# Retention heads of a decoder: plain transposes with added parts for y, centred value weights, and a later turn back and gate

## The chip, the cores and the metric

The kernel runs on all 8 cores of one Trainium2 chip. Each core computes one half of the rows of one of the four batch entries for its output, and all cores run the same program. The metric is the device time of the slowest core in microseconds (us), as the median of several runs. The profile shows one execution, on the slowest of its cores. Engines are named as the profile does: PE is TensorE, DVE is VectorE, ACT is ScalarE, POOL is GpSimd, SP is SyncE, which only issues DMAs here.

## The reference, cut to what matters

```python
# two layers, each on x of 512 rows x 512 columns per batch entry
xn  = layer_norm(x, ln_gamma, ln_beta)
q, k, v = xn @ Wq[i], xn @ Wk[i], xn @ Wv[i]         # 8 heads of 64 columns
scores  = einsum('bnhd,bmhd->bhnm', q, k) * D        # D: causal mask times decay per head
y       = einsum('bhnm,bmhd->bnhd', scores, v)
mu, var = mean and variance of y over the 64 columns of a head
y       = (y - mu) * rsqrt(var + EPS) * gn_gamma[i] + gn_beta[i]
ret     = (silu(xn @ Wg[i]) * y) @ Wo[i] + x
rn      = layer_norm(ret, ln_gamma, ln_beta)
x       = gelu(rn @ W1[i] + b1[i]) @ W2[i] + b2[i] + ret
```

An outer layer norm and residual surround these two layers. After them come a SmoothQuant int8 product of two stages and an MLP with a router; the change renames semaphores there and does nothing else.

The mean `mu` is linear in `v`: if from each row of a head's 64 columns of `Wv` the mean of those columns is taken away, each row of `v`, and so each row of `y`, has a mean of zero over the head.

## The kernel before

**Tiles and stages.** A chunk is two heads (128 columns) of the attention part, or a quarter of the FFN's hidden columns. There are four chunks per stage and two halves of 256 rows. `ITEMS` lists the eight items (chunk, half) of a stage in the order (0,0) (1,0) (0,1) (1,1) (2,0) (3,0) (2,1) (3,1); `i` is the item in its stage and `n` the attention item over both layers. Every engine runs its own list of instructions in the order in which the code writes them, and semaphores alone join the lists. So an engine that waits holds back all that stands behind it in its list. SP's list issues the loads of weights, a chunk ahead, into the two buffers of `raw_in` and `raw_out`.

**Precision.** A product in float32 is made of three products of two parts: `hi` (a rounded copy) and `low` (what is left of it). `split_product` issues hi x hi, hi x low, low x hi as lines L202, L203, L204 (L203 to L205 after the change). ScalarE makes the high parts, VectorE the low ones by `low` (L1083), and GpSimd takes half of the weights' split (L1630, L1659). A chunk's raw weights in `raw_in` are 2048 columns: the first 1024 are split by GpSimd, the last 1024 (`WSPLIT` onwards) by ScalarE and VectorE (`split_in`). The value weights, 512 columns, are the first of these last 1024.

**An attention item on PE.** Key and value product by rows (`kv_rows`, 24 products of 256 columns), query product (`role` 0), values of the item before (`values(n-1)`), key turn (`key_turn`), the output product of item n-2 (`attn_out`, first row tile), the sum turn of item n-1 (`sum_turn`), the second row tile of the output product, the scores of this item (`scores`, L394), in the first half the key state, the gate product (`role` 3), and at the end the turn back of item n-1 (`turn_back`, L444).

**The y chain of an item.** `values` leaves y transposed, as a high and a low part stacked in 128 partitions for each of the two heads, in bank 4. ScalarE copies it (`y_copy`, `y_parts`). `sum_turn` then multiplies it by `centre_stacked`, two stacked 64x64 identities less 1/64, which turns it to rows, adds the parts and takes the head's mean away, in one product:

```python
mm = pe.matmul(bank[5][:, at_:at_ + HEAD], yT[:, r, t * P:(t + 1) * P], centre[:, :], start=True, stop=True)
```

This is a product in plain float32 (L437). ScalarE squares the result (`y_square`, L891), VectorE sums the squares (`y_sum`, L1191) and adds EPS (L1193), GpSimd takes the power (L1634), VectorE scales (`y_scale`, L1199), PE turns back (`turn_back`, L444), ScalarE applies gamma and beta (`y_affine`), VectorE multiplies by the gate's silu (`gate`, L1205), ScalarE makes the high part (`gated_hi`, L879), VectorE the low one (`gated_low`), and `attn_out` uses both. All of it but `attn_out` runs in the item behind the one that made the values.

**Around it.** VectorE also takes the low parts of queries, keys and values, multiplies the scores by the mask (L1224), takes the low part of the masked scores of the first head; GpSimd takes that of the second (`diag_low_pool`, L1665). At the end of item 2 of layer 0 VectorE casts the identity to bf16 (L1314). At the borders of stages there are layer norms: `norm_stats` (statistics, L1109 to L1117), GpSimd's power, `norm_rows` (L1122), PE's `ln_turn` (L330), ScalarE's affine (L865) and `ln_split` (L1139, L1083) into `x_turned`. The first half's layer norm runs in the last item of the stage before, the second half's in item 1. `var_eps` is the op at L1117, `in_var_eps` that of the outer layer norm, L1163.

## Time and profile before

| | before |
|---|---|
| median of three runs | 525.63 us (525.57 to 573.52) |
| the profiled execution's own time | 525.25 us |
| its span, slowest core | 523.5 us (cores 521.6 to 523.5) |
| PE busy | 498.4 us (95%) |
| DVE busy | 363.4 us (69%) |
| ACT busy | 207.2 us (40%) |
| POOL busy | 240.8 us (46%) |

Attention items of layer 0 begin (first product of `kv_rows`) at 14.67, 27.60, 39.95, 51.00, 61.85, 73.18, 84.07 and 94.47 us, the FFN at 109.11; layer 1 begins at 202.09 and the quantizer's turn at 385.00.

How to read it: "busy" is the share of the span in which an engine has an instruction under way; matmuls are pipelined, so a PE that is busy is not at its peak, and what a product costs its successors is read from the distance of starts. In a timeline, the brackets at a row's end give the idle time ahead of it on its engine and the instruction that ended the idle time. In the chain of work (part 4) each step goes back to what released it.

### The profile page before, as it was taken

To read this page: it belongs to the slowest core of one execution; us is meant where nothing else is said; L and a number is where in the kernel's file an instruction comes from. 1 tells how busy PE (TensorE), PEld (TensorE's weight loads), DVE (VectorE), ACT (ScalarE), POOL (GpSimd) and SP (SyncE) were. 2 spreads that over 40 slices of the span, in tenths; PEclk is the share of its full clock that TensorE was granted. 3 is DMA by queue.
4 is the path that set the end of the run, shared out by engine and by line. 5 is a ranking of instruction groups with operands and counts; after the bars stand their busy time and mean duration, and the time that the engine had idled before them with its cause. 6 is when DMAs were issued, how large, how long until landed. Compare 5 with 4: busy or idle time off the path is not lost.

```text
span 523.5 us, 8806 instructions; the slowest of 8 cores (521.6 to 523.5 us)
## 1 busy us (share of the span) xinstructions
PE 498.4 (95%) x3511; PEld 439.1 (84%) x3514; DVE 363.4 (69%) x579; ACT 207.2 (40%) x395; POOL 240.8 (46%) x178
## 2 busy tenths in 40 slices
PE   7799999999999999999999899999999888999997
PEld 3688999888999988989999899899985545999986
DVE  5757766768666166767666786577487985699883
ACT  3245455473333133454544645143421541352320
POOL 1522753673453264226725732652553701574751
PEclk9999999999999999999999999999999999999999
DMA  8503202525223020013107284204023000063521
GB/s 219 211 1 101 102 1 64 179 83 158 84 82 100 21 80 1 1 41 99 65 0 241 78 274 153 100 4 159 1 82 120 1 1 1 1 233 130 185 98 40
DMA packets 10344, 47.07 MB, mean 90 GB/s; under 512 B 1728, under 2 KB 2112, under 8 KB 5952
## 3 DMA queue, kind: packets, MB, share of 16 engines
q1 hardware_dynamic: 10016, 46.42, 26.6%
q8 instruction: 28, 0.46, 0.3%
q10 hardware_dynamic: 288, 0.09, 0.1%
q14 instruction: 12, 0.10, 0.1%
HBM read 45.99 MB, written 0.52 MB: 89 GB/s over the span
## 4 chain that ended last, share of the span: by engine, by line
PE 72%; DVE 9%; POOL 7%; issue 7%; ACT 3%; DMA 1%; SPq 0%; POOLq 0%; ACTq 0%; DVEq 0%
PE bank L202 21%; PE bank L204 20%; PE bank L203 20%; PE bank L437 2%; PE bank L394 2%; POOL ffn_hidden L1630 1%; DMA resid<-x_rows_dram 1%; POOL w_in L1659 1%; PE bank L421 1%; POOL w_in L1650 1%; POOL y_rstd L1634 1%; PE bank L444 1%; PE bank L381 1%; PE bank L794 1%; POOL rstd L1639 1%
## 5 line engine op out<-in xcount | busy, mean ns | idle before, releaser
L202 PE MATMUL bank<-x_turned,w_in 128*128 128x256 f32 x528 | 152.1, 288 | 0.4 <-issue 0.4
L204 PE MATMUL bank<-x_turned,w_in 128*128 128x256 f32 x528 | 149.8, 284 | 0.0
L203 PE MATMUL bank<-x_turned,w_in 128*128 128x256 f32 x528 | 149.8, 284 | 0.0
L202 PEld LDWEIGHTS bank<-x_turned,w_in 128*128 128x128 f32 x528 | 101.5, 192 | 3.6 <-DVE w_in L1083 1.0
L203 PEld LDWEIGHTS bank<-x_turned,w_in 128*128 128x128 f32 x528 | 101.6, 192 | 0.7
L1630 POOL TENSOR_TENSOR ffn_hidden<-hidden,one 128x512 fp32r<-128x512 f32 x41 | 49.8, 1217 | 113.1 <-ACT hidden L969 77.4
L204 PEld LDWEIGHTS bank<-x_turned,w_in 128*128 128x128 f32 x528 | 101.6, 192 | 0.0
L1083 DVE TENSOR_TENSOR ffn_hidden<-hidden,ffn_hidden 128x512 fp32r<-128x512 f32 x41 | 55.5, 1362 | 47.7 <-POOL ffn_hidden L1630 47.7
L202 PE MATMUL bank<-w_out,ffn_hidden 128*128 128x512 f32 x164 | 64.8, 395 | 0.0
L203 PE MATMUL bank<-w_out,ffn_hidden 128*128 128x512 f32 x164 | 64.1, 391 | 0.0
L204 PE MATMUL bank<-w_out,ffn_hidden 128*128 128x512 f32 x164 | 63.9, 390 | 0.0
L1659 POOL TENSOR_TENSOR w_in<-raw_in,w_in 128x1024 fp32r<-128x1024 f32 x24 | 62.5, 2603 | 1.9
L969 ACT ACTIVATE hidden<-bank,params 128x256 f32<-128x256 f32 x64 | 30.2, 474 | 71.3 <-PE bank L204 71.2
L1630 POOL TENSOR_TENSOR w_in<-raw_in,one 128x1024 fp32r<-128x1024 f32 x24 | 45.9, 1912 | 11.8 <-DMA raw_in<-wa_attn_dram 8.6
L1083 DVE TENSOR_TENSOR w_in<-raw_in,w_in 128x1024 fp32r<-128x1024 f32 x24 | 45.0, 1880 | 1.1 <-ACT w_in L849 0.8
L855 ACT ACTIVATE w_out<-raw_out 128x1024 fp32r<-128x1024 f32 (+2 forms) x25 | 30.0, 1199 | 25.5 <-PE bank L204 25.5
L1083 DVE TENSOR_TENSOR w_out<-raw_out,w_out 128x1024 fp32r<-128x1024 f32 (+2 forms) x27 | 37.6, 1391 | 1.9 <-ACT w_out L855 1.8
L202 PE MATMUL bank<-w_in,x_turned 128*128 128x256 f32 x128 | 37.6, 293 | 1.0 <-DVE x_turned L1083 0.7
L204 PEld LDWEIGHTS bank<-w_out,ffn_hidden 128*128 128x128 f32 x164 | 30.8, 188 | 6.7
L203 PE MATMUL bank<-w_in,x_turned 128*128 128x256 f32 x128 | 36.1, 282 | 0.0
L204 PE MATMUL bank<-w_in,x_turned 128*128 128x256 f32 x128 | 36.1, 282 | 0.0
L202 PEld LDWEIGHTS bank<-w_out,ffn_hidden 128*128 128x128 f32 x164 | 30.9, 188 | 6.1 <-issue 0.4
(234 smaller groups left out, 915.7 us busy)
## 6 DMA issues: line engine op xcount, KB each, us to landing
raw_in<-wa_mlp_dram SPq DMA_DIRECT2D x9, 1024.0 KB, 7.6
raw_in<-wa_attn_dram SPq DMA_DIRECT2D x8, 1024.0 KB, 7.3
raw_in<-wa_ffn_dram SPq DMA_DIRECT2D x8, 1024.0 KB, 9.6
raw_out<-wb_ffn_dram SPq DMA_DIRECT2D x8, 1024.0 KB, 6.8
raw_out<-wb_mlp_dram SPq DMA_DIRECT2D x9, 512.0 KB, 4.9
raw_out<-wb_attn_dram SPq DMA_DIRECT2D x8, 256.0 KB, 3.9
quant_area_attn<-quant_w_dram SPq DMA_DIRECT2D x1, 1024.0 KB, 6.7
quant_area_attn<-x_rows_dram SPq DMA_DIRECT2D x1, 1024.0 KB, 11.9
```

The source lines that it names most:

```text
L202: pe.matmul(out_, wh, vh, start=start, stop=False)
L203: pe.matmul(out_, wh, vl, start=False, stop=False)
L204: return pe.matmul(out_, wl, vh, start=False, stop=stop)
L381: mm = pe.matmul(bank[4][:, 0:4 * HEAD], kR[:, part, t, :], v, start=(t, part) == (0, 0), stop=(t, part) == (HT - 1, 1))
L394: mm = pe.matmul(bank[2 + r][:, j * HALF:HALF + j * P], kT[rows, n % 2, kp, keys], qT[rows, n % 2, qp, rest], start=(kp, qp) == (0, 0), st ...
L421: mm = pe.matmul(o[:, rest], vH[:, n % 2, t, r, :, :].rearrange("p s n -> p (s n)"), S_diag[:, r, 0, cols], start=t == 0 and h == 0, stop= ...
L437: mm = pe.matmul(bank[5][:, at_:at_ + HEAD], yT[:, r, t * P:(t + 1) * P], centre[:, :], start=True, stop=True)
L855: act.activation(WB[:, g % 2, 0, 0:n], rawB[:, g % 2, 0:n], ACT.Copy).then_inc(s["wb_hi"], 1)
L969: act.activation(hid[:, ft, :], bank[ft][:, 0:HALF], ACT.Gelu_apprx_tanh, bias=b1[:, l * CHUNKS + c, ft:ft + 1]).then_inc(s["f_gelu"], 1)
L1083: return dve.tensor_tensor(dst, full, f(hi), ALU.subtract)
L1630: return pool.tensor_tensor(hi, full, one[:, 0:1].to_broadcast([P, n]), ALU.mult)
L1659: pool.tensor_tensor(WA[:, g % 2, 1, 0:WSPLIT], rawA[:, g % 2, 0:WSPLIT], f(WA[:, g % 2, 0, 0:WSPLIT]), ALU.subtract).then_inc(s["wa_lo_fi ...
```

## The change

**y is turned by plain transposes.** `sum_turn` issues four 128x128 transposes (by `ident`) in place of the four float32 products; the high and low part of a head now lie side by side, 512 columns in bank 5. A new VectorE operation adds them:

```diff
+            def y_add(n):
+                dve.wait_ge(s["a_summed"], n + 1)
+                if n:
+                    dve.wait_ge(s["a_turned"], n)
+                dve.tensor_reduce(y_both, y_turned[:, :, :, :].rearrange("p j s n -> p j n s"), AX.X, ALU.add).then_inc(s["y_added"], 1)
```

It writes `y_rows` in SBUF. `y_square` and `y_scale` read `y_rows` in place of bank 5; `y_scale` works in place.

**The value weights are centred.** The mean is taken away from the value weights in `raw_in`, before they are split, in two VectorE operations:

```diff
+            def centre_values(g, step):
...
+                v = rawA[:, g % 2, WSPLIT:WSPLIT + KT * P].rearrange("p (j n) -> p j n", n=HEAD)
+                if step == 0:
...
+                    dve.tensor_reduce(value_sums[:, :], v, AX.X, ALU.add).then_inc(s["v_centred"], 1)
+                else:
...
+                    dve.scalar_tensor_tensor(out=v, in0=value_sums[:, :].unsqueeze(2).to_broadcast([P, KT * 2, HEAD]), scalar=-1.0 / HEAD,
+                                             in1=v, op0=ALU.mult, op1=ALU.add).then_inc(s["v_centred"], 1)
```

Both steps stand, per chunk: ahead of the first weight split at the start (chunk 0 of layer 0), around the key's low part in item 0 (chunk 1), at the end of items 2 and 3 of both layers (chunks 2 and 3), and in FFN items 5 and 6 of layer 0 (chunks 0 and 1 of layer 1). ScalarE's high part of these weights waits for it. `centre_stacked`, its VectorE operation and one of six small DMAs at the start are gone.

**Turn back and gate move.** In items 2 to 6:

```diff
-                kv_rows(g, h, i in (0, 2))
+                kv_rows(g, h, i in (0, 2), n - 2 if 2 <= i < NI - 1 else -1)
...
-                if i >= 1:
+                if i == NI - 2:
                     turn_back(n - 1)
```

`kv_rows` issues the turn back of item n-2 after its first row tile. ScalarE's `y_affine` moves to the start of the item and `gated_hi` behind the copy of the keys; VectorE's `gate` moves to the start and `gated_low` behind the decayed values. Item 6 keeps turn back, affine and gate of item 5 at its own end. Item 6's own y is turned back inside the first head of the FFN, behind that head's second contraction tile, with affine and gate at the start of the FFN's item 0.

**Border orders.** In the FFN's item 0, `sum_turn(n)`, `attn_out(n-1)` and `turn_back(n)` each stand one head later (heads 1, 2, 3 in place of 0, 1, 2), and `attn_out(n)` one head later in item 1; ScalarE's weight splits and VectorE's order follow. In attention item 7 the op `var_eps` of the next layer norm moves behind the key's low part (`norm_eps`). In the last FFN item VectorE's `split_in` moves from the item's start to behind the norm's rows, and in layer 0 `ln_split` moves ahead of the second of the two low parts of the hidden rows. At the start of layer 1 GpSimd waits for the first `ln_low` of the layer before it splits weights. In the router four semaphores become one with counts 1 to 4.

**What stands where.** PE in item 2 of layer 0, before, from the key turn to the second row tile of the output product (bank 5 holds y by rows):

```order
L365 MATMUL bank0<-ident,k_rows 128x128 x2
L202 MATMUL bank6<-w_out,y_gated_parts 128x512
L203 MATMUL bank6<-w_out,y_gated_parts 128x512
L204 MATMUL bank6<-w_out,y_gated_parts 128x512
L437 MATMUL bank5<-centre_stacked,y_parts 128x64 x4
L202 MATMUL bank7<-w_out,y_gated_parts 128x512
L203 MATMUL bank7<-w_out,y_gated_parts 128x512
L204 MATMUL bank7<-w_out,y_gated_parts 128x512
```

The same place now:

```order
L371 MATMUL bank0<-ident,k_rows 128x128 x2
L203 MATMUL bank6<-w_out,y_gated_parts 128x512
L204 MATMUL bank6<-w_out,y_gated_parts 128x512
L205 MATMUL bank6<-w_out,y_gated_parts 128x512
L441 MATMUL bank5<-ident,y_parts 128x128 x4
L203 MATMUL bank7<-w_out,y_gated_parts 128x512
L204 MATMUL bank7<-w_out,y_gated_parts 128x512
L205 MATMUL bank7<-w_out,y_gated_parts 128x512
```

The four rows of the sum turn have become four transposes at the same place; the turn back is no longer at the item's end. PE at the border of items 2 and 3 of layer 0, before, from the last gate product to item 3's first key and value products:

```order
L202 MATMUL bank1<-x_turned,w_in 128x256
L203 MATMUL bank1<-x_turned,w_in 128x256
L204 MATMUL bank1<-x_turned,w_in 128x256
L444 MATMUL bank5<-ident,y_rows 128x128 x2
L202 MATMUL bank0<-w_in,x_turned 128x256
L203 MATMUL bank0<-w_in,x_turned 128x256
L204 MATMUL bank0<-w_in,x_turned 128x256
```

PE now, in item 3, from the end of the first row tile of the key and value product to the second:

```order
L203 MATMUL bank0<-w_in,x_turned 128x256
L204 MATMUL bank0<-w_in,x_turned 128x256
L205 MATMUL bank0<-w_in,x_turned 128x256
L448 MATMUL bank5<-ident,y_rows 128x128 x2
L203 MATMUL bank0<-w_in,x_turned 128x256
L204 MATMUL bank0<-w_in,x_turned 128x256
L205 MATMUL bank0<-w_in,x_turned 128x256
```

The turn back moved behind twelve products of the next item. VectorE at the end of item 3 and the start of item 4 of layer 0, before, from the masks on (`w_in<-raw_in,w_in` is the low part of the weights, `attn_work<-bank1` that of the queries, `v_decayed_rows` the first work of item 4):

```order
L1217 TENSOR_TENSOR resid<-resid,bank7 128x512
L1224 TENSOR_TENSOR bank2<-bank2,causal 128x384
L1199 TENSOR_TENSOR y_rows<-bank5,y_rstd 128x256
L1224 TENSOR_TENSOR masked_scores_49<-bank3,causal 128x384
L1083 TENSOR_TENSOR attn_work<-bank2,attn_work 128x384
L1205 TENSOR_TENSOR bank5<-bank5,gate_silu 128x256
L1083 TENSOR_TENSOR y_gated_parts<-bank5,y_gated_parts 128x256
L1245 TENSOR_TENSOR v_decayed_rows<-bank0,decays 128x256
L1083 TENSOR_TENSOR attn_work<-bank1,attn_work 128x256
L1083 TENSOR_TENSOR w_in<-raw_in,w_in 128x1024
```

VectorE at the same place now:

```order
L1262 TENSOR_TENSOR resid<-resid,bank7 128x512
L1269 TENSOR_TENSOR bank2<-bank2,causal 128x384
L1244 TENSOR_TENSOR y_rows<-y_rows,y_rstd 128x256
L1269 TENSOR_TENSOR masked_scores_49<-bank3,causal 128x384
L1097 TENSOR_TENSOR attn_work<-bank2,attn_work 128x384
L1170 TENSOR_REDUCE value_column_sums<-raw_in 128x8
L1173 SCALAR_TENSOR_TENSOR raw_in<-value_column_sums,raw_in 128x512
L1250 TENSOR_TENSOR bank5<-bank5,gate_silu 128x256
L1292 TENSOR_TENSOR v_decayed_rows<-bank0,decays 128x256
L1097 TENSOR_TENSOR y_gated_parts<-bank5,y_gated_parts 128x256
L1097 TENSOR_TENSOR attn_work<-bank1,attn_work 128x256
L1097 TENSOR_TENSOR w_in<-raw_in,w_in 128x1024
```

Two centring rows stand ahead of the gate, which is now that of item 2 and part of item 4; its low part stands behind the decayed values. VectorE in FFN item 7 of layer 0 and the start of layer 1, before (`ffn_hidden<-hidden` are the low parts of hidden rows, `x_rows` the norm's rows, `x_turned<-x_affine` the layer norm's split):

```order
L1217 TENSOR_TENSOR resid<-resid,bank 128x512 x2
L1083 TENSOR_TENSOR w_in<-raw_in,w_in 128x1024
L1109 BN_STATS stats<-resid 128x6 x2
L1113 BN_AGGR mean_var<-stats 128x2 x2
L1117 TENSOR_SCALAR var_eps<-mean_var 128x2
L1122 TENSOR_SCALAR x_rows<-resid,mean_var,rstd 128x512 x2
L1083 TENSOR_TENSOR ffn_hidden<-hidden,ffn_hidden 128x512 x2
L1139 CAST x_turned<-x_affine 128x2x256
L1083 TENSOR_TENSOR x_turned<-x_affine,x_turned 128x2x256
L1139 CAST x_turned<-x_affine 128x2x256
L1083 TENSOR_TENSOR x_turned<-x_affine,x_turned 128x2x256
```

VectorE at the same place now:

```order
L1262 TENSOR_TENSOR resid<-resid,bank 128x512 x2
L1128 BN_STATS stats<-resid 128x6 x2
L1132 BN_AGGR mean_var<-stats 128x2 x2
L1122 TENSOR_SCALAR var_eps<-mean_var 128x2
L1141 TENSOR_SCALAR x_rows<-resid,mean_var,rstd 128x512 x2
L1097 TENSOR_TENSOR w_in<-raw_in,w_in 128x1024
L1097 TENSOR_TENSOR ffn_hidden<-hidden,ffn_hidden 128x512
L1158 CAST x_turned<-x_affine 128x2x256
L1097 TENSOR_TENSOR x_turned<-x_affine,x_turned 128x2x256
L1158 CAST x_turned<-x_affine 128x2x256
L1097 TENSOR_TENSOR x_turned<-x_affine,x_turned 128x2x256
L1097 TENSOR_TENSOR ffn_hidden<-hidden,ffn_hidden 128x512
```

The weights' low part moved behind the norm's rows, and the layer norm's split stands between the two low parts of hidden rows.

## Rows read from the trace of the kernel before

**Rows 1.** The page: its span, PE's busy line, the chain's shares by engine.

```profile
span 523.5 us, 8806 instructions; the slowest of 8 cores (521.6 to 523.5 us)
PE 498.4 (95%) x3511; PEld 439.1 (84%) x3514; DVE 363.4 (69%) x579; ACT 207.2 (40%) x395; POOL 240.8 (46%) x178
PE 72%; DVE 9%; POOL 7%; issue 7%; ACT 3%; DMA 1%; SPq 0%; POOLq 0%; ACTq 0%; DVEq 0%
```

**Rows 2.** Windows: length, busy of PE, PEld, DVE, ACT, POOL, clock, DMA.

```profile
25.00:30.00 5.00, 5.00 (x35) 5.00 (x35) 2.18 (x6) 1.49 (x4) 0.90 (x2) 0.75 0.00 0
51.00:61.85 10.85, 10.85 (x94) 10.15 (x92) 9.17 (x17) 5.38 (x12) 7.94 (x5) 1.00 0.18 51
94.47:109.11 14.64, 13.31 (x114) 12.72 (x112) 11.85 (x25) 7.85 (x18) 11.21 (x8) 1.00 0.38 124
```

**Rows 3.** Waits of PE by group: total us, number, the longest.

```profile
PE bank L394 <- DVE attn_work L1083: 4.2, 3, 2.6
PE bank L444 <- DVE y_rows L1199: 3.2, 4, 1.2
```

**Rows 4.** PE's timeline (start us, us, operation) at item 3's sum turn, a layer norm's turn.

```profile
57.65 1.01 PE L437 MATMUL bank<-centre_stacked,y_parts 128*128 128x64 f32 x8
58.48 0.47 PE L202 MATMUL bank<-w_out,y_gated_parts 128*128 128x512 f32 x1
...
128.77 1.03 PE L330 MATMUL bank<-ident,x_rows 128*128 128x128 f32 x8
129.56 0.48 PE L202 MATMUL bank<-w_out,ffn_hidden 128*128 128x512 f32 x1
```

**Rows 5.** Groups by line and form: busy us, mean ns of one, idle before.

```profile
L330 PE MATMUL bank<-ident,x_rows 128*128 128x128 f32 x56 | 7.3, 274 | 0.4 <-DVE x_rows L1122 0.4
...
L891 ACT ACTIVATE y_squares<-bank 128x256 f32<-128x256 f32 x16 | 6.2, 386 | 6.3 <-PE bank L437 6.3
...
L1442 DVE TENSOR_REDUCE quant_scales<-bank 128x1 f32<-128x512 f32 x4 | 2.5, 674 | 0.0
...
L1518 DVE SCALAR_TENSOR_TENSOR quant_area_attn<-bank,quant_scales,hidden 128x512 f32<-128x512 f32 x2 | 1.5, 746 | 0.8 <-PE bank L739 0.8
```

**Rows 6.** Timeline of item 3 of layer 0: POOL, DVE, and PE's scores.

```profile
51.93 1.02 POOL L1665 TENSOR_TENSOR attn_work<-masked_scores,attn_work 128x384 fp32r<-128x384 f32 x1 [1.97 <-ACT attn_work L926]
52.91 1.89 POOL L1630 TENSOR_TENSOR w_in<-raw_in,one 128x1024 fp32r<-128x1024 f32 x1
54.88 2.39 POOL L1659 TENSOR_TENSOR w_in<-raw_in,w_in 128x1024 fp32r<-128x1024 f32 x1
...
53.20 0.42 DVE L1083 TENSOR_TENSOR y_gated_parts<-bank,y_gated_parts 128x256 fp32r<-128x256 f32 x1 [0.45 <-ACT y_gated_parts L879]
53.54 1.34 DVE L1314 CAST ident_bf<-ident 128x128 bf16<-128x128 f32 x1
...
56.34 2.02 DVE L1083 TENSOR_TENSOR w_in<-raw_in,w_in 128x1024 fp32r<-128x1024 f32 x1
...
59.35 0.91 PE L394 MATMUL bank<-attn_work 64*128 64x256 f32 x12
```

**Rows 7.** Timeline of the start: PE's first product, DVE's op for the outer norm.

```profile
14.67 0.36 PE L202 MATMUL bank<-w_in,x_turned 128*128 128x256 f32 x1
...
20.35 1.85 DVE L1163 TENSOR_SCALAR in_var_eps<-mean_var 128x2 f32<-128x2 f32 x1
```

**Rows 8.** Timeline of item 7 of layer 0: DVE's eps op and PE's scores.

```profile
101.34 0.63 DVE L1117 TENSOR_SCALAR var_eps<-mean_var 128x2 f32<-128x2 f32 x1
...
102.78 0.39 PE L394 MATMUL bank<-attn_work 64*128 64x256 f32 x2 [0.81 <-DVE attn_work L1083]
```

**Rows 9.** Timeline of FFN item 7 of layer 0 and layer 1's first product.

```profile
189.30 1.27 DVE L1083 TENSOR_TENSOR w_in<-raw_in,w_in 128x1024 fp32r<-128x1024 f32 x1
...
194.83 0.33 PE L330 MATMUL bank<-ident,x_rows 128*128 128x128 f32 x1 [0.42 <-DVE x_rows L1122]
...
202.09 0.36 PE L202 MATMUL bank<-w_in,x_turned 128*128 128x256 f32 x1 [0.69 <-DVE x_turned L1083]
```

**Rows 10.** Timeline of PE at the quantizer's first turn.

```profile
385.00 0.30 PE L620 MATMUL bank<-ident,quant_area_attn 128*128 128x128 f32 x1 [0.95 <-DVE quant_area_attn L1122]
```

139 lines of the change are left out of this document (90 added, 49 removed).

## The prediction, made before the change was run

> **What bounds the kernel now.** The profiled execution took 525.25 us, 523.5 of it inside the slowest core's span; the median of the three runs is 525.63, 0.4 more. The sum below is made against 525.25. I read the page first [rows 1]: TensorE is busy 95% of the span and makes 72% of the chain that ended last, VectorE 9%. So time can come from TensorE's own work or from its few waits, and any work given to another engine costs only where TensorE comes to wait for it. Next the windows, cut at the starts of the attention items [rows 2]: in item 3 of layer 0 TensorE has no idle time at all and VectorE is busy 9.17 of 10.85 us; in item 7, before the FFN, TensorE idles 14.64 - 13.31 = 1.33 us. Then the waits of TensorE [rows 3]: score products wait for VectorE's low parts (2.6 of the 4.2 us are the first item's), turn back waits 3.2 us in four places, which lie at items 1 and 7 of the two layers. Last the timelines of the places that the change touches [rows 4, 6 to 10].
>
> **The change, part by part.**
>
> *Sum turn, 16 times.* The four float32 products appear as eight records of 64 columns; from the first start to the next product's start they hold TensorE 58.48 - 57.65 = 0.83 us [rows 4]. Plain transposes of the same 128x128 shape stand in the layer norm's turn: eight in 129.56 - 128.77 = 0.79 us, 0.10 each, so four cost 0.40. The saving is 0.43 per item. It counts in full in items 2 to 5 of both layers, where TensorE never waits: 8 x 0.43 = -3.4 us. In item 6 the turn back stays at the item's end while its input comes later (next part): I take 0.25 of 0.43, twice, -0.5. In items 1 and 7 TensorE waits for something else behind it, so it is worth nothing there by itself.
>
> A rule speaks against this part. The Trainium skill, "TensorE: Matmul & The Clock Gate", Part 4 on the PE-mode transpose, gives some 275 ns for a 128x128 transpose in a kernel; four would be an estimated 1.1 us, and the whole change of the sum turn a loss instead of a gain. This case's trace reports 274 ns as the mean of one [rows 5], but eight that follow one another start 0.10 us apart [rows 4], and starts are what the next product sees.
>
> *Parts added by VectorE, 16 times.* y_add reduces 512 PSUM elements to 256: 0.67 us by the 512-element PSUM reduction of the same engine [rows 5]. It also opens a gap: VectorE now waits for ScalarE's square of what it just wrote, some 0.5 us (estimate: the square's 0.39 us [rows 5] and a hand-over). So the y chain and the masks behind it come about 1.1 us later. The scale's result is wanted later as well: turn back goes from the end of an item to the middle of the next item's key and value product, twelve products in, at the window's mean of 10.85 / 94 = 0.115 us some 1.4 us on [rows 2]. That covers it in items 1 to 5. What is queued behind is the gate; it moves past the first VectorE work of the next item, and its output is wanted only by the output product after values and key turn, some 50 products or 5.8 us into the item: hidden.
>
> *Centring.* Eight times per program (a chunk each) a 512-element reduction, 0.67, and a 512-element scalar_tensor_tensor, 0.75 [rows 5]: 1.42 us. For layer 1's first two chunks this lies in FFN items with idle VectorE time and costs nothing (without that cover 1.4 each). For chunks 2 and 3 it stands at the end of items 2 and 3, ahead of the gate, and there the price is a meeting with GpSimd. This is item 3 before [rows 6]: GpSimd's diagonal low part, then its two halves of the weight split, 51.93 to 57.27, back to back. VectorE's own split at 56.34 has two SBUF inputs and takes 2.02 us instead of 1.27 [rows 9], that is, it gets going only when GpSimd's op ends; the cast at 53.54 likewise ends with GpSimd's op at 54.8. The new scalar_tensor_tensor is such an op too. It waits for the diagonal low part, itself later by 0.7 behind VectorE's masks and output split, and then holds GpSimd back for 0.65. So GpSimd's last half ends near 57.27 + 1.3 = 58.6, VectorE's split at 59.8, the key's low part at 60.2. TensorE wants its scores at 59.35 - 0.43 for item 2's sum turn and about 0.15 more within item 3, 58.8: a stall of 1.4 us. In layer 0 the bf16 identity's cast stands between centring and gate and loses one GpSimd op more; I estimate 2.3. Item 4 starts with VectorE behind by that much and has the same split, centring and GpSimd load: 2.1 in each layer. The upper bound is 2.3 + 1.4 + 2 x 2.1 = 7.9. The lower: item 3 has 10.85 - 9.17 = 1.7 us of idle VectorE time for 0.67 + 1.42 = 2.1, an overflow of 0.4, four times 1.6. I take 5.5, nearer the upper end, since the row at 56.34 shows the meeting happening already.
>
> The Trainium skill, "SBUF — State Buffer", Who interferes with whom, says a VectorE instruction with two SBUF inputs and a GpSimd one that reads SBUF exclude each other, and that a tensor_reduce never contends. By it, as by those rows, the sum has 5.5 here; with independent ports it would have 1.6.
>
> *Start.* First centring stands ahead of the first weight split: TensorE's first product [rows 7] moves from 14.67 by up to 1.42. But TensorE then waits 2.6 us for the first scores [rows 3], and on that path stands a var_eps op of 1.85 us that ran beside GpSimd's split [rows 7]; begun later, it is short. I take +0.4, between 0 and 1.4. One small DMA less on SyncE's queue: nothing, the weights behind it land before they are wanted.
>
> *Item 7 into the FFN.* The eps op (0.63) moves behind the key's low part, on which the scores wait 0.81 [rows 8]: scores 0.5 earlier. Turn back and attention outputs move one head later, which ends TensorE's waits for the gate. Against that the square now waits for y_add, and ScalarE's affine for the FFN's layer norm is queued behind the square: the FFN's first head still ends on that chain. Net -0.45 per layer, -0.9, between 0 and the 1.33 idle of [rows 2] twice.
>
> *FFN to layer 1.* The split (1.27 at 189.30) moves behind the layer norm's rows, ending the 0.42 wait at 194.83, and the layer norm's split goes ahead of the second low part, and GpSimd's weight split waits for it: the first product at 202.09 no longer waits 0.69 [rows 9]. Together 1.1 by idle time; starts are held up more than the modelled idle shows, so -1.5, between 0 and -1.9.
>
> *Last FFN item.* The same move of the split ends the wait of 0.95 before the quantizer's turn [rows 10], and all behind it is one chain: -1.0. Renaming four router semaphores costs nothing: the same four waits.
>
> Sum: -3.4 - 0.5 + 5.5 + 0.4 - 0.9 - 1.5 - 1.0 = -1.4, so 525.25 - 1.4 = 523.9 us.
>
> **The rivals.**
>
> A. *VectorE's new work fits.* If the meetings with GpSimd fall out well, the stalls are 1.6 or less: 525.25 - 6.9 + 1.6 = 520.0, and with none 518.4. With the whole of both borders gained (-2.7 and -1.9) 516.2. For: between its ops VectorE idles in every item. Against: the two ops of VectorE that end with GpSimd's [rows 6]. Chance 0.31, of which 0.08 lies beyond 2%: from 25 to 30 us the granted clock was 0.75 on this core [rows 2], part of it at the lower level of 1.2 GHz, the cores' spans go from 521.6 to 523.5 [rows 1], and a start without that dip would give some 1.9 more.
>
> B. *The other side: centring falls behind a whole half of GpSimd's split.* If the scalar_tensor_tensor comes after the 1.89 us op at 52.91 has started, gate, ScalarE's split and key low part are all that much later: 4 x 1.9 = 7.6 on top of the upper bound's 7.9 instead of 5.5: 523.9 + 2.4 + 7.6 = 533.9. It decides from the point where VectorE's reduction ends after GpSimd's diagonal low part does. For: before the change VectorE reaches the low part of the gate, at this place, at 53.20 and GpSimd leaves the diagonal one at 52.91 [rows 6], 0.3 apart. Against: VectorE reaches centring before GpSimd in item 2. Chance 0.14, with one item in two so hit some 529; 0.03 beyond 2%.
>
> C. *The borders don't move.* If the layer norm chains bound the starts of FFN and layer anyway, -2.4 is gone: 526.3. Chance 0.11.
>
> D. *Transposes cost their reported duration.* Four of 0.274 us [rows 5] are 1.10 against 0.83, 16 x 0.27 = +4.3 in place of -3.9: 532.1. Against it the starts 0.10 apart speak [rows 4], and clearly. Chance 0.02. The rule of the Trainium skill's Part 4 above would be this rival.
>
> **How the numbers follow.** The forecast, stalls of 4 to 7.9 with borders near my values, is 522.4 to 526.3 with chance 0.42. The range 515 to 530 adds all of A but its far end, C and half of B, and leaves out about 2 in 10. A measurement of this kernel tells 2% from no change: 515.1 and 536.1. Faster 0.08 (A's end), slower 0.03 (B's end), the rest 0.89.
>
> **What would show it.** Right: the four transposes hold TensorE 0.4 us between starts; in items 3 and 4 of both layers TensorE waits 1 to 2 us for VectorE's low part before scores (or for ScalarE's y copy before sum turn), and the weight split on VectorE starts after a GpSimd op's end; the waits before the quantizer's turn and the first product of layer 1 are gone. Wrong: items 3 and 4 without such waits and a time under 520 (A); the scalar_tensor_tensor of centring with over 2 us and a time near 530 (B); TensorE still waiting at 202 (C).

## The result and the profile after

The changed kernel takes 528.24 us (median of four runs, 527.90 to 528.32) against 525.60 us: a ratio of 1.0051, 95% interval 1.0038 to 1.0065. The forecast was 523.9, a gain of 1.4; the kernel became slower, though the time lies within the range of 515 to 530. A time in this document is the median over all executions of a kernel; a ratio and its interval leave out those in which the cores of one die show a lower clock and a longer time. The page of the profiled execution, its span, PE's busy line and the chain's shares:

```profile
span 526.5 us, 8735 instructions; the slowest of 8 cores (523.0 to 526.5 us)
...
PE 493.4 (94%) x3450; PEld 432.5 (82%) x3450; DVE 380.2 (72%) x610; ACT 209.4 (40%) x395; POOL 246.9 (47%) x178
...
PE 64%; DVE 16%; issue 7%; POOL 6%; ACT 5%; DMA 2%; SPq 0%; POOLq 0%; DVEq 0%; ACTq 0%
```

Against [rows 1], PE has 5.0 us less work and a span 3.0 us longer: it is idle for 8 us more. VectorE has 16.8 us more work, and its share of the chain went from 9% to 16%.

Where the time went is read from the starts of PE's products. An item's length is the distance from its first key and value product to the next item's; stretch E runs from item 7's start to the first output product of the FFN (so item 7, FFN item 0 and the heads of FFN item 1), stretch F from there to the next item's output product. Medians over the eight cores, both layers added:

| stretch | forecast, us | measured, us |
|---|---|---|
| start and item 0 of layer 0 | +0.4 | -0.2 |
| items 1 and 2, at the full clock | -0.9 | -1.0 |
| a second stretch at the lower clock, in item 2 | none | +1.3 on 7 of 8 cores |
| items 3 and 4 (stalls less sum turn) | +3.8 | +4.1 |
| item 5 | -0.9 | -1.0 |
| item 6 | -0.5 | +0.3 |
| stretch E | -0.9 | -0.9 |
| stretch F | none | +1.8 |
| FFN's end to layer 1, with its item 0 | -1.5 | -1.9 |
| last FFN item | -1.0 | -0.4 |

The forecast's column sums to -1.5, its -1.4 up to rounding, the other to +2.1, by which the median of the cores' spans grew as well (522.8 to 525.0). The measured +2.6 is that of the slowest core, and on that core the start and item 0 took 27.60 us before and 28.28 now; in the changed kernel the cores differ by over 2 us there (25.7 to 28.3).

**The parts themselves.** Groups by line and form (busy us, mean ns of one, idle before):

```profile
L1230 DVE TENSOR_REDUCE y_rows<-bank 128x256 f32<-128x512 f32 x16 | 11.0, 685 | 3.4 <-PE bank L441 3.2
...
L441 PE MATMUL bank<-ident,y_parts 128*128 128x128 f32 x64 | 9.9, 278 | 0.9 <-ACT y_parts L896 0.8
...
L1173 DVE SCALAR_TENSOR_TENSOR raw_in<-value_column_sums,raw_in 128x512 f32<-128x512 f32 x8 | 6.6, 820 | 0.2
...
L1170 DVE TENSOR_REDUCE value_column_sums<-raw_in 128x8 f32<-128x512 f32 x8 | 5.4, 679 | 0.9 <-DMA raw_in<-wa_attn_dram 0.8
```

PE's timeline (start us, us) at the sum turn in item 4 of layer 0:

```profile
71.28 0.66 PE L441 MATMUL bank<-ident,y_parts 128*128 128x128 f32 x4
71.69 0.47 PE L203 MATMUL bank<-w_out,y_gated_parts 128*128 128x512 f32 x1
```

The four transposes hold PE 71.69 - 71.28 = 0.41 us, the addition takes 0.685, the centring 0.68 and 0.82: the forecast's 0.40, 0.67, 0.67 and 0.75. The reported 278 ns of a transpose is, as before, not what it costs the next product: four hold PE for 0.41 us.

**Items 3 and 4 of layer 0.** Timeline of DVE, POOL and PE; item 3 starts at 52.44, item 4 at 64.20:

```profile
54.99 0.80 DVE L1173 SCALAR_TENSOR_TENSOR raw_in<-value_column_sums,raw_in 128x512 f32<-128x512 f32 x1
55.70 1.91 DVE L1367 CAST ident_bf<-ident 128x128 bf16<-128x128 f32 x1
...
55.19 2.34 POOL L1689 TENSOR_TENSOR w_in<-raw_in,one 128x1024 fp32r<-128x1024 f32 x1
...
60.56 0.66 PE L441 MATMUL bank<-ident,y_parts 128*128 128x128 f32 x4 [0.65 <-ACT y_parts L896]
...
66.58 1.01 POOL L1724 TENSOR_TENSOR attn_work<-masked_scores,attn_work 128x384 fp32r<-128x384 f32 x1 [1.57 <-ACT attn_work L937]
67.56 2.34 POOL L1689 TENSOR_TENSOR w_in<-raw_in,one 128x1024 fp32r<-128x1024 f32 x1
69.98 2.39 POOL L1718 TENSOR_TENSOR w_in<-raw_in,w_in 128x1024 fp32r<-128x1024 f32 x1
...
70.50 2.95 DVE L1097 TENSOR_TENSOR w_in<-raw_in,w_in 128x1024 fp32r<-128x1024 f32 x1
...
73.93 0.91 PE L400 MATMUL bank<-attn_work 64*128 64x256 f32 x12 [1.30 <-DVE attn_work L1097]
```

As forecast, the cast ends with GpSimd's op (57.61 and 57.53), GpSimd's first half takes 2.34 us where it took 1.89 [rows 6], and VectorE's weight split takes 2.95 us, because GpSimd's second half began 0.5 us ahead of it. It ends 1.08 us after that half (73.45 and 72.37); in item 3 before [rows 6] it was 1.09. In item 3 PE waits 0.65 us for ScalarE's y copy ahead of the sum turn, in item 4 the scores wait 1.30. One thing went further than forecast: GpSimd's first op, put at 0.7 us later, starts 2.38 us into item 4, where before it started 0.93 into items 3 [rows 6] and 4.

**Item 2 of layer 0.** Timeline of DVE and PE:

```profile
38.15 0.42 DVE L1236 TENSOR_REDUCE y_square_sums<-y_squares 128x4 f32<-128x256 f32 x1 [1.52 <-ACT y_squares L900]
...
39.14 0.69 DVE L1097 TENSOR_TENSOR x_turned<-x_affine,x_turned 128x512 fp32r<-128x512 f32 x1
...
40.80 0.69 DVE L1097 TENSOR_TENSOR x_turned<-x_affine,x_turned 128x512 fp32r<-128x512 f32 x1
...
39.98 0.35 PE L203 MATMUL bank<-w_in,x_turned 128*128 128x256 f32 x1 [0.90 <-DVE x_turned L1097]
41.64 0.36 PE L203 MATMUL bank<-w_in,x_turned 128*128 128x256 f32 x1 [0.72 <-DVE x_turned L1097]
```

Windows of the same stretch (length, busy of PE, PEld, DVE, ACT, POOL, granted clock, DMA):

```profile
40.00:42.00 2.00, 1.28 (x9) 1.10 (x10) 1.96 (x5) 0.00 (x0) 0.00 (x0) 0.99 0.00 0
42.00:44.00 2.00, 2.00 (x11) 2.00 (x11) 1.63 (x5) 1.68 (x5) 0.32 (x1) 0.50 0.04 8
44.00:46.00 2.00, 2.00 (x14) 2.00 (x13) 1.78 (x3) 0.43 (x2) 0.69 (x1) 0.66 0.00 0
46.00:48.00 2.00, 2.00 (x20) 2.00 (x19) 1.10 (x3) 1.15 (x4) 0.00 (x0) 1.00 0.49 131
```

Item 1's turn back no longer waits, but item 2's products wait in its place, for the layer norm's split that stands behind the sum of the squares of y. After the two waits, 0.90 and 0.72 us, the clock went to 0.50, the 1.2 GHz level, and the item took 12.46 us instead of 11.17. On three cores this happened in layer 0, on four others in layer 1, on core 0 in neither, and core 0 has the shortest span, 523.0 us. The two waits stand in both layers on all eight cores.

**The borders.** PE's timeline at FFN item 1's layer norm, at layer 1's first product and at the quantizer's turn:

```profile
132.56 1.07 PE L334 MATMUL bank<-ident,x_rows 128*128 128x128 f32 x8 [0.75 <-DVE x_rows L1141]
...
204.42 0.28 PE L203 MATMUL bank<-w_in,x_turned 128*128 128x256 f32 x1
...
388.05 1.09 PE L626 MATMUL bank<-ident,quant_area_attn 128*128 128x128 f32 x8 [0.56 <-ACT hidden L982]
```

The wait of 0.69 ahead of layer 1 [rows 9] is gone. That ahead of the quantizer's turn shrank from 0.95 [rows 10] to 0.56 and has another cause: VectorE's rows come early enough, and PE waits for ScalarE's gelu of the last head (`hidden`, L982). And there is a new wait of 0.75 ahead of the layer norm's turn in FFN item 1.

### The profile page after: what moved, and what is told of

It is laid out like the page before. It is cut to its first block, busy times and chain, and to the rows that moved or that the text cites. A ratio compares the mean times of both kernels' runs of the same rounds, so it can differ in the third digit from the quotient of the medians.

```text
span 526.5 us, 8735 instructions; the slowest of 8 cores (523.0 to 526.5 us)
## 1 busy us (share of the span) xinstructions
PE 493.4 (94%) x3450; PEld 432.5 (82%) x3450; DVE 380.2 (72%) x610; ACT 209.4 (40%) x395; POOL 246.9 (47%) x178
## 4 chain that ended last, share of the span: by engine, by line
PE 64%; DVE 16%; issue 7%; POOL 6%; ACT 5%; DMA 2%; SPq 0%; POOLq 0%; DVEq 0%; ACTq 0%
PE bank L203 20%; PE bank L205 19%; PE bank L204 19%; POOL y_rstd L1693 2%; DMA raw_in<-wa_attn_dram 2%; DVE w_in L1097 1%; DVE x_rows L1141 1%; ACT w_in L858 1%; DVE y_rows L1230 1%; PE bank L400 1%; DVE attn_work L1097 1%; POOL w_in L1709 1%; POOL rstd L1698 1%; PE bank L387 1%; DVE y_rows L1244 1%
## 5 line engine op out<-in xcount | busy, mean ns | idle before, releaser
L1689 POOL TENSOR_TENSOR ffn_hidden<-hidden,one 128x512 fp32r<-128x512 f32 x41 | 52.9, 1294 | 108.9 <-ACT hidden L982 73.2
L982 ACT ACTIVATE hidden<-bank,params 128x256 f32<-128x256 f32 x64 | 30.2, 474 | 68.8 <-PE bank L205 68.7
L1689 POOL TENSOR_TENSOR w_in<-raw_in,one 128x1024 fp32r<-128x1024 f32 x24 | 48.1, 2004 | 16.6 <-DMA raw_in<-wa_attn_dram 11.3
L1097 DVE TENSOR_TENSOR w_in<-raw_in,w_in 128x1024 fp32r<-128x1024 f32 x24 | 46.3, 1929 | 3.5 <-ACT w_in L858 3.4
L203 PE MATMUL bank<-w_in,x_turned 128*128 128x256 f32 x128 | 38.3, 299 | 5.5 <-DVE x_turned L1097 5.4
L1097 DVE TENSOR_TENSOR w_out<-raw_out,w_out 128x1024 fp32r<-128x1024 f32 (+2 forms) x27 | 36.5, 1352 | 1.5 <-ACT w_out L864 1.4
L205 PE MATMUL bank<-w_in,x_turned 128*128 128x256 f32 x128 | 36.8, 288 | 0.0
L204 PE MATMUL bank<-w_in,x_turned 128*128 128x256 f32 x128 | 36.7, 287 | 0.0
L858 ACT ACTIVATE w_in<-raw_in 128x1024 fp32r<-128x1024 f32 x24 | 25.3, 1055 | 28.4 <-DMA raw_in<-wa_mlp_dram 20.3
L205 PEld LDWEIGHTS bank<-w_out,ffn_hidden 128*128 128x128 f32 x164 | 30.8, 188 | 6.7
```

Of the source, the lines that this page charges most:

```text
L203: pe.matmul(out_, wh, vh, start=start, stop=False)
L204: pe.matmul(out_, wh, vl, start=False, stop=False)
L205: return pe.matmul(out_, wl, vh, start=False, stop=stop)
L858: act.activation(WA[:, g % 2, 0, WSPLIT:2048], rawA[:, g % 2, WSPLIT:2048], ACT.Copy).then_inc(s["wa_hi_rest"], 1)
L982: act.activation(hid[:, ft, :], bank[ft][:, 0:HALF], ACT.Gelu_apprx_tanh, bias=b1[:, l * CHUNKS + c, ft:ft + 1]).then_inc(s["f_gelu"], 1)
L1097: return dve.tensor_tensor(dst, full, f(hi), ALU.subtract)
```

## The experiments

Each run's ratio is to the kernel before on the same chip (525.5 to 526.3 us). Item lengths are medians over the cores in the profiled execution, layer 0 / layer 1:

| | before | after | no centring | keys first | product | three orders | cast later |
|---|---|---|---|---|---|---|---|
| item 3 | 10.87 / 10.87 | 11.77 / 11.47 | 11.04 / 11.04 | 11.77 / 10.41 | 10.87 / 10.88 | 11.76 / 10.40 | 10.41 / 10.41 |
| item 4 | 11.35 / 11.35 | 12.63 / 12.71 | 12.25 / 12.26 | 13.36 / 13.43 | 11.35 / 11.35 | 11.97 / 12.03 | 12.02 / 12.03 |

"No centring", "keys first" and "product" are runs 1 to 3 below, "three orders" is run 11 and "cast later" run 14.

**1. Centring of chunks 2 and 3 left out.**

```diff
-                if i in (2, 3):
-                    centre_both(chunk_of(2 * l, i))
```

> The changed kernel without centring the value weights of chunks 2 and 3 (both layers), so y keeps its mean in those chunks' heads. Theory: the meeting of centring with GpSimd's weight split is what makes items 3 and 4 longer; they took 11.76, 12.66, 11.46 and 12.71 us against 10.85, 11.33, 10.88 and 11.35 before, and with 0.43 us saved per sum turn they should come to 10.4, 10.9, 10.4, 10.9: 6.0 us less, 522 to 523 us in all. Rival: the added reduction of y and the gap it opens on VectorE do it, centring is incidental: items 3 and 4 stay over 11 and 12 us, the time at 527 or more.

526.98 us, ratio 1.0017 (1.0006 to 1.0028). Items 3 and 4 get shorter by only 0.73 and 0.38 us in layer 0, 0.43 and 0.45 in layer 1, together 2.0 of the 6.0 us expected; they stay over 11 and 12 us, as the rival had it. The meeting in item 4 (timeline of DVE, POOL, PE) is there without centring:

```profile
66.32 3.29 DVE L1097 TENSOR_TENSOR w_in<-raw_in,w_in 128x1024 fp32r<-128x1024 f32 x1
...
66.14 2.39 POOL L1716 TENSOR_TENSOR w_in<-raw_in,w_in 128x1024 fp32r<-128x1024 f32 x1
...
70.09 0.91 PE L400 MATMUL bank<-attn_work 64*128 64x256 f32 x12 [1.23 <-DVE attn_work L1097]
```

VectorE's split starts 0.18 us after GpSimd's second half, takes 3.29 us where it took 1.27 [rows 9], and again ends 1.08 us after it. Counted with the 0.43 us that each sum turn should have saved, centring is a third of the loss in these items, 2.0 of 5.9.

**2. The keys' low part ahead of the weight split (items 3 and 4).**

```diff
-                if i in SPLIT_IN_AT and i < NI - 1 and i:
-                    split_in(chunk_of(2 * l, SPLIT_IN_AT[i]))
                 dve.wait_ge(s["k_hi"], n + 1)
                 low(kT[:, n % 2, 1, :], bank[0][:, 0:HALF], kT[:, n % 2, 0, :]).then_inc(s["k_low"], 1)
+                if i in SPLIT_IN_AT and i < NI - 1 and i:
+                    split_in(chunk_of(2 * l, SPLIT_IN_AT[i]))
```

> The changed kernel with VectorE's low part of the keys ahead of its part of the weight split in items 3 and 4. Theory: without centring item 4 still took 12.25 us, and there the split began 0.18 us after GpSimd's second half, took 3.29 us, and the keys' low part, hence the scores, stood behind it; so the order split, keys is what turns VectorE's small delays into a stall. With the keys first the scores' waits of 1.30 us (item 4, layer 0), 1.0 (item 3, layer 1) and 1.37 (item 4, layer 1) go: 524.6 us (524.0 to 525.5); item 3 of layer 0 stays at 11.77. Rival: the split then ends later still, the chain of y behind it is late, and the next item waits for its turn back: items 3 to 5 together as long as now, 527 to 528.5.

528.48 us, ratio 1.0049 (1.0030 to 1.0068): no gain. Item 3 of layer 1 lost its stall (10.41), but item 4 became 0.7 us longer. POOL and PE in item 4 of layer 0:

```profile
70.39 2.39 POOL L1718 TENSOR_TENSOR w_in<-raw_in,w_in 128x1024 fp32r<-128x1024 f32 x1
72.73 1.71 POOL L1733 TENSOR_TENSOR attn_work<-v_decayed_rows,attn_work 128x256 fp32r<-128x256 f32 x1
74.41 0.72 POOL L1739 TENSOR_TENSOR attn_work<-k_rows,attn_work 128x256 fp32r<-128x256 f32 x1
...
75.27 0.71 PE L387 MATMUL bank<-attn_work 128*128 128x256 f32 x4 [1.39 <-POOL attn_work L1739]
```

The scores run at once, and the key state behind them waits 1.39 us for GpSimd's low part of the keys: GpSimd was as late as VectorE. The rival's time came out, and in part its mechanism: PE's turn back inside item 4 now waits 0.45 us for VectorE's scaling.

**3. The float32 product back, no addition, no centring; moves and borders kept.** In `sum_turn`, with `y_add` and the centring gone:

```diff
-                        mm = pe.transpose(bank[5][:, at_:at_ + P], yT[:, r, t * P:(t + 1) * P], ident[:, :])
+                        mm = pe.matmul(bank[5][:, at_:at_ + HEAD], yT[:, r, t * P:(t + 1) * P], centre[:, :], start=True, stop=True)
```

> The changed kernel with the sum turn by the float32 product again, so without VectorE's addition and without centring the weights; the later turn back and gate and all border orders stay. Theory: GpSimd and VectorE are late in items 3 and 4 because the addition and its hand-over put the masks 1.1 us later and centring adds to it, and FFN item 0 to 1 is long because the same 1.1 us lies on the chain to the layer norm's turn. Then items 3 and 4 go to 10.9 and 11.35 us, items 5 and 6 to 10.9 and 10.4, the stretch FFN item 0 to 1 from 13.07 to 12.2: 523.0 us (521.5 to 524.0). Rival: the later turn back and gate cost the time themselves: items 3 and 4 stay at 11.4 and 12.2 or more, 526 us.

525.38 us, ratio 0.9995 (0.9986 to 1.0005). Items 3 and 4 are to 0.01 us what they were before, so addition and centring together make all of their loss, and with the float32 product the later turn back and gate cost nothing there. But stretch F stayed at 13.06 us: the theory's second half failed.

**4. The layer norm's split first in item 1.**

```diff
                     y_add(n - 1)
+                if i == 1:
+                    ln_split(2 * l, 1, (0,))
+                if 1 <= i < NI - 1:
                     y_sum(n - 1)
```

(and its second half ahead of the scaling).

> The changed kernel with VectorE's first half of the layer norm split in item 1 ahead of the sum of the squares of y, and the second half ahead of the scaling. Theory: the products of item 2 wait 1.18 and 1.00 us (between starts) in both layers for this split, which stands behind y's chain; moved ahead of it the waits go, 1.3 to 1.7 us per layer, and with them the stretch at the lower clock in item 2 that most cores show in one of the layers (1.25 us): 524.2 us (523.6 to 525.4). Rival: the turn back of item 0's y, now scaled later, waits instead inside item 2: 527.5 to 528.2 us. Second rival: the clock falls in item 2 all the same: 525.4.

525.37 us, ratio 0.9986 (0.9972 to 0.9999). Item 1 went from 11.81 to 10.68 and from 10.78 to 9.73; item 2 stayed at 11.16, and no core shows the lower clock in it. So the waits came from VectorE's order, and without them the clock did not fall.

**5. Item 0's turn back at the end of item 1 again.**

```diff
-                if i == NI - 2:
+                if i in (1, NI - 2):
                     turn_back(n - 1)
```

> The changed kernel with item 0's turn back at the end of item 1 again, as before the change, and nothing else moved back. Theory: one wait of 1.4 us at the end of item 1 takes the place of two waits in item 2 (1.18 and 1.00 between starts); TensorE loses about as much by waiting, and if it is the second wait that lets the clock fall, no core shows the lower clock in item 2 and the slowest cores gain 1.2 us: 527.0. Rival: the clock falls there whichever way the waits lie: 528.2 or more.

527.23 us, ratio 1.0013 (1.0003 to 1.0023). PE's timeline at the end of item 1, and below it a window of the same core behind it:

```profile
40.12 0.44 PE L448 MATMUL bank<-ident,y_rows 128*128 128x128 f32 x2 [1.41 <-DVE y_rows L1244]
```

```profile
42.00:44.00 2.00, 2.00 (x19) 2.00 (x19) 1.64 (x4) 1.69 (x6) 0.69 (x1) 1.00 0.03 8
```

Items 1 and 2 take 22.97 and 21.94 us together, as in the changed kernel at the full clock (22.98 and 21.94), and no core shows the lower clock. So the fall cost the 1.3 us by which item 2 is longer where it shows, and the wait itself was only moved by the change. The product run had the two waits too, a little shorter (0.66 and 0.72 us in layer 0, 0.52 and 0.71 in layer 1), and its clock stayed at 1.00 in item 2 on all cores.

**6. The last output product back behind head 0, the scaling ahead of the weight split.**

```diff
-                    split_in(chunk_of(2 * l + 1, SPLIT_IN_AT[i]))
                     y_scale(n)
+                    split_in(chunk_of(2 * l + 1, SPLIT_IN_AT[i]))
...
-                    if i == 1 and ft == 1:
+                    if i == 1 and ft == 0:
                         attn_out(n)
```

> The changed kernel with the last output product of attention back behind the first head of FFN item 1, and in FFN item 0 the scaling of y ahead of VectorE's weight split. Theory: the wait of 1.14 us ahead of the layer norm's turn in FFN item 1 of both layers comes from the chain output product, residual, statistics, rows having started one head later; FFN item 1 goes from 13.07 to 12.2 us, twice, 526.5 us. Rival: the output product then waits for the gate's low part by as much: no change, 528.2.

530.50 us, ratio 1.0078 (1.0060 to 1.0096). Stretch F fell to 12.13 as expected, but E rose by 1.77:

```profile
122.51 0.39 PE L203 MATMUL bank<-x_turned,w_in 128*128 128x256 f32 x1 [0.70 <-DVE w_in L1097]
125.52 0.47 PE L203 MATMUL bank<-w_out,y_gated_parts 128*128 128x512 f32 x1 [1.31 <-DVE y_gated_parts L1097]
```

The output product now waits for the gate (second row): the rival, and dearer than it said, since the later weight split holds up item 1's first head as well (first row).

**7 to 10. The border between attention and FFN.** Four more runs; the names in brackets are those of the table below. FFN items 0 and 1 in the old order ("old order"):

```diff
-                    if i == 0 and ft == 1:
+                    if i == 0 and ft == 0:
                         sum_turn(n)
...
```

The kernel before with the border orders alone, without the later heads ("borders alone"):

```diff
+                    norm_eps("ln", 2 * (2 * l + 1) + 1)
                     ln_rows(2 * l + 1, 0)
...
+                    if i == NI - 1 and not last and j == 1:
+                        ln_split(2 * l + 2, 0)
...
```

The kernel before with transposes and addition alone, which leaves the head's mean in y ("y parts alone"):

```diff
-                        mm = pe.matmul(bank[5][:, at_:at_ + HEAD], yT[:, r, t * P:(t + 1) * P], centre[:, :], start=True, stop=True)
+                        mm = pe.transpose(bank[5][:, at_:at_ + P], yT[:, r, t * P:(t + 1) * P], ident[:, :])
...
+                    y_add(n - 1)
                     y_sum(n - 1)
```

And the changed kernel with FFN items 0 and 1 and item 6's turn back, affine and gate as before ("item 6 back"):

```diff
-                if i == NI - 2:
+                if i >= NI - 2:
                     turn_back(n - 1)
```

> The changed kernel with FFN items 0 and 1 in the order of before: the sum turn behind head 0, the output product behind head 1, turn back behind head 2, the last output product behind head 0 of item 1, ScalarE's and VectorE's weight splits and scaling to match; item 6's turn back stays inside head 0. Moving only the last product and the scaling added 0.83 us per layer. Theory: a chain bounds this stretch, from item 7's y over scaling, gate, output product and statistics to the layer norm's turn, and the wait only moves along it; item 7 and FFN item 0 to 1 together (44.14 us now, 43.68 before) stay within 0.4 us: 528.2. Rival: each head by which the sum turn comes later costs its time; together back to 43.7 or less: 527.3 or less.

> The kernel before with the border orders alone: var_eps behind the keys' low part in item 7, the weight split behind the norm's rows in the last FFN items, the layer norm's split ahead of the second low part, GpSimd's wait at layer 1. Theory: the gains seen in the changed kernel come from these alone: FFN items 6 and 7 of layer 0 0.64 and 1.27 us, layer 1's item 0 0.45, the last FFN item 0.36, together 2.7, and up to 0.5 more in each item 7: 525.6 - 2.9 = 522.7 us (522.0 to 523.3). Rival: they hang on the other parts (turn back and centring moved): 524.5 or more.

> The kernel before with the plain transposes and VectorE's addition alone (squares and scaling read the sum); the head's mean is not taken away. Turn back and gate stay at the items' ends. Theory: the addition and the hand-over to ScalarE's square put y's chain and the masks 1.1 us later, more than the 0.43 us saved, so the turn back at the items' ends waits and VectorE's weight split in item 4 meets GpSimd's: items 2 to 6 each 0.1 to 0.9 us longer, 528 to 530 us. Rival: the chain has room, the saving of 0.43 counts in ten or more items: 521 to 523 us.

> The changed kernel with item 6's turn back, affine and gate at the end of item 7 again and FFN items 0 and 1 in the order of before: of the border between attention and FFN only var_eps behind the keys stays changed. Item 7 and the FFN to its item 1 took 43.68 us before, 44.14 after, 43.88 with the border orders alone, 43.97 with the transposes and the addition alone, 44.32 with everything but those. Theory: var_eps (+0.20) and the addition of y (+0.29) make the 0.46 us, and the later heads and turn back only decide where TensorE waits: 44.1 to 44.2 us, 528.3 in all. Rival: item 6's turn back inside head 0 holds up the gate and with it the chain; without it 43.7 us, 527.3 or less.

| | before | after | old order | borders alone | y parts alone | product | item 6 back |
|---|---|---|---|---|---|---|---|
| stretch E, us | 31.52 | 31.07 | 32.00 | 31.72 | 31.81 | 31.26 | 32.01 |
| stretch F, us | 12.16 | 13.06 | 12.16 | 12.16 | 12.15 | 13.06 | 12.15 |
| sum | 43.68 | 44.13 | 44.16 | 43.88 | 43.96 | 44.32 | 44.16 |
| time, us | 525.60 | 528.24 | 528.97 | 523.62 | 529.63 | 525.38 | 528.20 |
| ratio | | 1.0051 | 1.0065 | 0.9962 | 1.0075 | 0.9995 | 1.0056 |

The intervals of the last five are 1.0050 to 1.0081, 0.9948 to 0.9976, 1.0058 to 1.0092, 0.9986 to 1.0005 and 1.0041 to 1.0071. The order of heads decides only whether the wait lies in E or in F. With the old order 0.20 us come from `var_eps` behind the keys (borders alone; run 13, which has the FFN's border orders without it, has 31.52 again) and 0.28 from the y parts; their sum is the 0.48 of the last column. The later heads cost nothing on top with the y parts (44.13 against 44.16), but 0.44 with the product (44.32 against 43.88).

Why `var_eps` costs time shows in item 7 of layer 0 with the borders alone (timeline of PE and DVE, item start 95.02):

```profile
102.78 0.92 PE L394 MATMUL bank<-attn_work 64*128 64x256 f32 x12 [0.28 <-DVE attn_work L1083]
...
103.53 1.00 DVE L1127 TENSOR_SCALAR x_rows<-resid,mean_var,rstd 128x512 f32<-128x512 f32 x2 [0.81 <-POOL rstd L1646]
...
109.64 0.44 PE L444 MATMUL bank<-ident,y_rows 128*128 128x128 f32 x2 [0.94 <-DVE y_rows L1204]
```

and before (item start 94.47):

```profile
102.79 1.00 DVE L1122 TENSOR_SCALAR x_rows<-resid,mean_var,rstd 128x512 f32<-128x512 f32 x2 [0.16 <-POOL rstd L1639]
...
108.89 0.44 PE L444 MATMUL bank<-ident,y_rows 128*128 128x128 f32 x2 [0.53 <-DVE y_rows L1199]
```

The scores do wait 0.28 us instead of 0.81 [rows 8]. But GpSimd's power starts from `var_eps`, so VectorE waits 0.81 us for it instead of 0.16 ahead of the norm's rows, and PE's turn back, behind VectorE's later work, starts 14.62 us into the item instead of 14.42.

Two more things follow. The border orders alone make the kernel 0.38% faster: 1.93 us at layer 1 and 0.36 in the last FFN item, less 0.20 in each stretch E, 1.9 in all where 2.9 were expected; the time is above the expected 522.0 to 523.3. And the y parts alone, without centring, make it 0.75% slower: with turn back at the items' ends, items 3 to 5 go from 10.87, 11.35, 10.90 to 11.99, 11.11, 11.37, so in items 3 and 5 the chain eats more than the sum turn saves. The time is the expected one; the place, item 4, was not.

**11 and 12. Orders on top of either sum turn.** The changed kernel with the orders of runs 2 and 4 and, in item 4, GpSimd's low parts ahead of its second half; and the product kernel of run 3 with the order of run 4. GpSimd's edit in item 4:

```diff
-                    split_in(chunk_of(2 * l, SPLIT_IN_AT[i]))
+                    split_in(chunk_of(2 * l, SPLIT_IN_AT[i]), (0,) if i == 4 else (0, 1))
...
+                if i == 4:
+                    split_in(chunk_of(2 * l, SPLIT_IN_AT[i]), (1,))
```

> The changed kernel with three orders changed: the layer norm's split first in item 1; VectorE's low part of the keys ahead of its weight split in items 3 and 4; and in item 4 GpSimd's low parts of values and keys ahead of the second half of its weight split. Theory: with the keys first alone, item 4's wait went to GpSimd's low part of the keys (1.39 us ahead of the key state), which stands behind 4.7 us of weight split; with both moved item 4 goes from 12.65 and 12.71 to 11.3 us, item 3 of layer 1 from 11.47 to 10.4, items 1 and 2 as with the split first: 521.2 us (520.3 to 522.5). Rival: a third engine's work is as late (the power for the scaling, ScalarE's copy): item 4 stays over 12 us, 523.8.

> The kernel of the run beside it (float32 product, later turn back and gate, border orders) with the layer norm's split in item 1 ahead of the sum of the squares and of the scaling. Theory: the waits of item 2's first products go as they did with the split moved in the changed kernel (1.13 and 1.05 us, and the stretch at the lower clock): 2.2 to 3.4 us less than the run beside it, 519.9 us (519.0 to 521.3). Rival: with the float32 product the turn back of item 0's y is later and waits inside item 2: 522 or more.

The first takes 522.90 us, ratio 0.9947 (0.9930 to 0.9964), above its range of 520.3 to 522.5. Item 4 came to 11.97 and 12.03, halfway to the expected 11.3: neither the scores nor the key state wait any more, but PE's turn back inside item 4 does (layer 0, core 7, item start 61.52):

```profile
63.58 0.44 PE L448 MATMUL bank<-ident,y_rows 128*128 128x128 f32 x2 [0.46 <-DVE y_rows L1244]
...
69.33 0.66 PE L441 MATMUL bank<-ident,y_parts 128*128 128x128 f32 x4 [0.18 <-ACT y_parts L896]
```

The scaling of item 2's y, behind the addition, is now the last. So the rival is half right: item 4 stays near 12 us, but for VectorE's order, not for a third engine. The second takes 522.55 us, 0.9938 (0.9923 to 0.9953), 2.8 less than the product alone, within the expected 2.2 to 3.4: items 1 and 2 gave 1.07 us in each layer. The forecast time of 519.9 was missed because the run beside it was 2.4 us over its own.

**13 and 14. The gains put together.** On the kernel before: the orders at the FFN's end, the layer norm's split first, and item 0's turn back, it alone, inside item 2:

```diff
-                kv_rows(g, h, i in (0, 2))
+                kv_rows(g, h, i in (0, 2), n - 2 if i == 2 else -1)
```

On the changed kernel: the three orders, FFN item 0 and item 6 as before, and the identity's cast moved to the FFN's items:

```diff
-                if n == 2:
+                if i == 2 and l == 0:
                     dve.wait_ge(s["consts_loaded"], 16 * CONSTS)
```

> The kernel before with what the runs showed to gain: in the last FFN items the weight split behind the norm's rows and the layer norm's split ahead of the second low part, GpSimd's wait at layer 1, in item 1 the layer norm's split ahead of the sum of squares and the scaling, and item 0's turn back, it alone, inside item 2's key and value product. Var_eps, all other turn backs, the float32 product of the sum turn and FFN item 0 as before. Theory: 1.93 us at layer 1, 0.36 in the last FFN item, 1.2 in items 1 and 2 of each layer: 525.7 - 4.7 = 521.0 us (520.2 to 521.8). Rival: the later scaling makes item 2's turn back wait and half of 2.4 is lost: 522.2.

> The changed kernel with the three orders of the run that moved layer norm split, keys and GpSimd's low parts (522.9 us), item 6 and FFN item 0 as before, and the identity's cast moved from item 2 to FFN item 2 of layer 0. Theory: item 3 of layer 0 (11.76 us there, 10.40 in layer 1, which has no cast) goes to 10.4, all else stays: 521.5 us (520.9 to 522.3). Rival: item 4 of layer 0, now reached earlier, waits for the engines instead: 522.7.

The first takes 521.37 us, ratio 0.9928 (0.9913 to 0.9943), the second 521.5 and 521.3 us in the two executions that its ratio counts, 0.9925 (0.9907 to 0.9942). Both beat both kernels and cannot be told from one another. In the second, item 3 of layer 0 fell from 11.76 to 10.41, so the cast was the whole difference between the layers.

## Why the prediction was wrong

**Sum turn: right in size, not cashed everywhere.** The four transposes gained 0.42 us, forecast 0.43; item 5 kept it (0.48 and 0.49). In item 6 I had put a gain of 0.25, measured is a loss of 0.15: the item now holds two turn backs, item 4's and item 5's, and the second waits 0.29 us for the later scaling, as it did not before.

**Addition and its gap: the durations right, the reach too short.** 0.685 us and a hand-over of about 0.5 came as forecast, and the turn backs inside the items do not wait. But the sentence "That covers it in items 1 to 5" looked at the turn back alone. In item 1 the same chain ends in the layer norm's split (below), and in items 3 and 4 the masks behind the addition hold up GpSimd's whole list: diagonal, weight split, values, keys.

**Items 3 and 4: size right, split between causes wrong.** The forecast was +3.8, measured +4.1; the cast and item 4's weight split end with GpSimd's ops, as the step said. The Trainium skill, "SBUF — State Buffer", Who interferes with whom, has a VectorE op with two SBUF inputs and a GpSimd op that reads SBUF exclude each other; the trace agrees, by the split, which took 2.95 us and ended 1.08 us after GpSimd's op. I priced all of it under centring, with half of the delay from the masks. Runs 1 and 3 show centring to make 2.0 us of 5.9 and the addition the rest, and run 2 shows what I did not name at all: behind the scores, GpSimd's low part of the keys was as late in item 4, so that an order on VectorE alone gains nothing in all.

**Items 1 and 2: a wait that took the place of the one removed.** I gave item 1 no gain "by itself" and item 2 the full 0.43, and did not ask what PE would wait for in item 2 once the turn back left item 1's end. It is the layer norm's split, as late as the turn back had been, because both hang on one square (run 5: the same length either way). That cost little of itself, -1.0 against -0.9. But behind the two waits the clock fell on 7 of 8 cores, 1.3 us that no term of the sum had.

**Item 7 into the FFN: the step that failed.** I forecast -0.9 for this border, and it cost +0.9. Stretch E gave the -0.9, but by luck: `var_eps` cost there what it should have gained, and the later heads took 0.93 us per layer out of E only to put 0.90 into F. I did not follow the chain beyond the output products. "Turn back and attention outputs move one head later, which ends TensorE's waits for the gate" is true, but the last output product starts residual, statistics and rows by as much later, and the layer norm's turn in FFN item 1 waits 0.75: +1.8 us in two layers, forecast at nothing. Runs 6 to 10 show that none of the orders of heads tried gains it back, and that with the old one 0.48 us per layer remain: 0.20 from `var_eps` behind the keys, which I had put at a gain of 0.5 by the scores' wait alone, and 0.28 from the addition.

**Start:** -0.2 for +0.4, within the differences between the cores. **FFN to layer 1: right**, -1.9 for -1.5, and run 8 has it without the rest of the change. **Last FFN item: over-sized**, -0.4 for -1.0, because I did not name what is late next: ScalarE's gelu.

**The rivals.** A, that VectorE's work fits, fell with the stalls of items 3 and 4. B is borne out in part: in item 4 VectorE's split, not the centring, fell behind a half of GpSimd's, by 0.5 us. C is half right: the border to the FFN did not gain, that to layer 1 did. D is refuted by the 0.41 us between starts. The sign was lost by stretch F (+1.8), the clock (+1.3), item 6 (+0.8 against its term) and the last FFN item (+0.6): 4.5 us against a forecast gain of 1.4.
